# Four places for the stacked queries of an attention kernel, all loaded as the attention begins

### What does this kernel compute?

```python
q_u = (q + pos_bias_u).transpose(0, 2, 1, 3)
q_v = (q + pos_bias_v).transpose(0, 2, 1, 3)
matrix_bd = jnp.matmul(q_v, p.transpose(0, 1, 3, 2))
matrix_bd = rel_shift(matrix_bd)[:, :, :, :T] * scale
scores = jnp.matmul(q_u, k.transpose(0, 1, 3, 2)) * scale + matrix_bd
attn = jax.nn.softmax(scores.astype(jnp.float32), axis=-1).astype(x.dtype)
out = jnp.matmul(attn, v)
```

### What was edited?

`q_stack` gets four places, one for each pair. The queries of head 4 are loaded ahead of the first store of raw scores, and those of heads 5, 6 and 7 after the stores of chunks 1, 2 and 3; the two waits for a free place and the loads in the later halves go.

```diff
--- before.py
+++ after.py
@@ -22,8 +22,9 @@
 BIAS_ROW = 3
 STEP = 4
 QUERIES, KEYS, RAW = 0, 1, 2
-Q_SLOTS, K_SLOTS, Q_ROWS = 2, 2, 2
-Q_LOADS = (1, 0, 2, 1)
+Q_SLOTS, K_SLOTS, Q_ROWS = 4, 2, 2
+SCRATCH = 512
+Q_LOADS = (1, 0, 1, 1)
 
 
 def wait(engine, semaphore, value):
@@ -873,6 +874,7 @@
     LAST_ADDED = tuple(range(WHOLE + 1, WHOLE + QUARTERS + 1))
     MOMENTS_BESIDE = (N - 3, N - 1)
     PROJECT_BESIDE = (N - 5, N - 3, N + 3)
+    QUERIES_AFTER = {1: 5, 2: 6, 3: 7}
     KEYS_OF = (PARTS, s.T - PARTS)
     OUT_ROWS = (((0, s.TT),), ((0, 112), (112, s.T - s.TT)))
     with ExitStack() as ctx:
@@ -1062,13 +1064,14 @@
                   .then_inc(bd_loaded[half % BUFFERS][part], 16)
 
             def load_queries(head):
-                wait(sp, raw_ready, 2 * s.GROUPS * (head // 2 - Q_SLOTS + 1))
-                wait(sp, q_turned, s.PAIRS * (head // 2 - Q_SLOTS + 1))
                 load_stack(sp, s, q_stack, parts, QUERIES, QUERY_SLOTS, head, q_loaded)
 
 
+            load_queries(4)
             for c in range(CHUNKS * HALVES):
                 store_raw(c)
+                if c in QUERIES_AFTER:
+                    load_queries(QUERIES_AFTER[c])
                 half, late = divmod(c, CHUNKS)
                 if c == CHUNKS:
                     load_bd(0, 0)
@@ -1078,9 +1081,6 @@
                 elif late and half >= 1:
                     if half > 1:
                         load_bd(half - 1, 0)
-                    pair, rest = divmod(half, 4)
-                    if pair and rest in (1, 2) and 2 * pair + rest + 1 < s.H:
-                        load_queries(2 * pair + rest + 1)
             load_bd(HALVES - 2, 1)
             load_bd(HALVES - 1, 0)
             load_bd(HALVES - 1, 1)
@@ -1464,7 +1464,7 @@
     from concourse import mybir as _mybir
     from concourse.bass_utils import run_bass_kernel_spmd as _run
 
-    nc = _bacc.Bacc("TRN2", target_bir_lowering=False, num_devices=CORES)
+    nc = _bacc.Bacc("TRN2", target_bir_lowering=False, num_devices=CORES, dynamic_dma_scratch_size=SCRATCH)
     x = _np.ascontiguousarray(inputs["x"])
     own = x.shape[0] // CORES
     steps, width = x.shape[1], x.shape[2]
```

### What did one profiled run look like?

One profiled execution on the slowest core, in us unless ns is written; L12 is line 12 of the kernel. 1 busy time (PEld: TensorE's weight loads), 2 busy tenths in 40 slices (PEclk: granted clock), 3 DMA queues, 4 the chain that ended last, 5 costly groups with the idle time before them and its releaser, 6 DMA issues. The chain is left out here.

```text
span 301.9 us, 5616 instructions; the slowest of 8 cores (297.0 to 301.9 us)
## 1 busy us (share of the span) xinstructions
PE 274.3 (91%) x1768; PEld 201.6 (67%) x1768; DVE 217.1 (72%) x599; ACT 165.9 (55%) x476; POOL 106.5 (35%) x129
## 2 busy tenths in 40 slices
PE   1999999999999999669998999999899989999980
PEld 1887978888888888544574666666566656666750
DVE  3579699999954003396666267978897979998864
ACT  2352740213030002359565678898989898957762
POOL 8300000013000000331191277565956595655510
PEclk9999999999999999958997558999999999999995
DMA  7981925521000000000389998999999999993013
GB/s 170 296 264 31 314 78 211 197 85 32 5 0 1 2 0 0 1 2 0 123 220 263 242 314 247 274 331 338 299 294 315 341 315 284 286 282 127 1 47 92
DMA packets 40949, 50.75 MB, mean 168 GB/s; under 512 B 2904, under 2 KB 38584, under 8 KB 39992
## 3 DMA queue, kind: packets, MB, share of 16 engines
q1 hardware_dynamic: 40396, 50.14, 55.7%
q10 hardware_dynamic: 524, 0.25, 0.4%
HBM read 28.35 MB, written 18.86 MB: 156 GB/s over the span
## 5 line engine op out<-in xcount | busy, mean ns | idle before, releaser
L1118 POOL TENSOR_TENSOR e_sb<-e_sb,inverse 128x504 f32<-128x504 f32 x64 | 65.6, 1029 | 51.8 <-DVE inverse L1347 51.6
L348 PE MATMUL gram_p<-x_parts 128*128 128x512 f32 (+1 forms) x312 | 77.7, 357 | 0.0
L1290 ACT ACTIVATE e_sb<-x_neg,neg_max 128x252 f32<-128x252 f32 x128 | 63.9, 507 | 16.3 <-DVE neg_max L1358 13.6
L348 PEld LDWEIGHTS gram_p<-x_parts 128*128 128x128 f32 x312 | 58.4, 188 | 10.6 <-issue 1.3
L1358 DVE CUSTOM_DVE_ANT_0 x_neg<-s_p,bd 128x252 f32<-128x252 f32 x128 | 48.1, 414 | 10.8 <-DMA bd<-scratch_scores 6.8
L999 DVE COPY e_t<-e_p 128x512 f32<-128x512 f32 x56 | 38.3, 685 | 12.7 <-PE o_p L1219 10.8
L1201 PE MATMUL e_p<-ident,e_sb 128*128 128x128 f32 x256 | 43.5, 295 | 3.6 <-POOL e_sb L1118 1.9
L1219 PE MATMUL o_p<-e_t,v_sb 128*32 128x128 f32 x512 | 41.6, 285 | 0.2 <-ACT e_t L999 0.2
L1276 ACT ACTIVATE raw_sb<-raw_p 128x272 f32<-128x272 f32 x110 | 37.3, 394 | 7.7 <-PE raw_p L1138 7.7
L351 PE MATMUL gram_p<-x_parts 128*128 128x512 f32 x104 | 41.1, 395 | 0.0
L1201 PEld LDWEIGHTS e_p<-ident,e_sb 128*128 128x128 f32 x256 | 29.5, 147 | 14.6 <-issue 5.5
(11 more groups left out here) (179 smaller groups left out, 349.5 us busy)
## 6 DMA issues: line engine op xcount, KB each, us to landing
scratch_scores<-raw_sb SPq DMA_DIRECT2D x32, 544.0 KB, 6.1
bd<-scratch_scores SPq DMA_DIRECT2D x32, 504.0 KB, 7.6
x_raw<-in_x_chunks SPq DMA_DIRECT2D x4, 1536.0 KB, 7.1
q_stack<-parts SPq DMA_DIRECT2D x18, 128.0 KB, 5.9
x_raw<-in_x_chunks SPq DMA_DIRECT2D x2, 768.0 KB, 8.3
x_raw<-in_x_chunks SPq DMA_DIRECT2D x1, 1280.0 KB, 12.2
x_in<-in_x_own SPq DMA_DIRECT2D x4, 256.0 KB, 8.0
p_stack<-pos_parts SPq DMA_DIRECT2D x24, 32.0 KB, 1.8
```

The source lines that it names most:

```text
L348: nc.tensor.matmul(gram_p[bank][:, 0:2 * lags * s.D], high, data[:, t + lag:t + lag + lags, :, :].rearrange("p t a c -> p (t a c)"), start ...
L1118: nc.gpsimd.tensor_tensor(data, data, inverse[:, n % E_SLOTS, :].unsqueeze(2).to_broadcast([s.TT, 2, s.T]), ALU.mult).then_inc(normed, 1)
L1290: nc.scalar.activation(e_sb[:, n % E_SLOTS, a, 0:s.T], x_neg[:, n % 2, a, :], ACT.Exp, scale=-1.0, bias=neg_max[:, n % 2, a:a + 1], accum_ ...
```

### How fast was the old version?

| what | value |
|---|---|
| time, median of 3 | 304.08 us (303.4 to 304.46) |
| the profiled execution's own time | 303.71 us |
| its span on the slowest core, core 1 | 301.9 us |
| spans of the eight cores | 297.0 to 301.9 us |
| granted TensorE clock, mean of core 1 | 0.938 |
| busy: PE, DVE, ACT, POOL | 91%, 72%, 55%, 35% |
| DMA: bytes, mean rate | 50.75 MB, 168 GB/s |
| `q_stack<-parts` | 18 transfers of 128 KB, 5.9 us to landing |
| `scratch_scores<-raw_sb` | 32 transfers of 544 KB, 6.1 us |
| `bd<-scratch_scores` | 32 transfers of 504 KB, 7.6 us |

### What did the forecast say?

The prediction took TensorE's steps to bound most of the attention and a store-and-load chain its start. It added 2.5 us of delay to 304.08 us and subtracted 0.3 us: about 306.3 us, range 303.8 to 309.0 us.

### What happened to the run time?

Slower: a run takes 1.5% more time than it did.

The changed kernel is slower: its time over that of the kernel before is 1.0147, with a 95% interval of 1.0095 to 1.0200, which on 304.08 us is 4.5 us (2.9 to 6.1). The medians of four executions each are 309.91 us (307.86 to 314.41) and 304.27 us (303.4 to 304.74). In some executions one die of the chip, four of its cores, ran longer at a lower granted clock; they are left out of the ratios (of the changed kernel the one of 314.41 us), and where an experiment has none or too few others, the spans of undisturbed cores are compared instead.

A forecast was written before the change was run, and what follows sets the result against it.

The forecast's parts named there:

- the start is bound by a chain of a store and a load, and the rest by TensorE: Attention stage: VectorE waits 6.8 us for loads of shifted scores, 5.3 us of it in the start; elsewhere TensorE's steps bind.
- the loads bring about 2.5 us of delay: Start of the attention: four moved query loads delay the load of scores that ends the 3.87 us wait by 2.5 us.
- 3 us of free DMA time: From 145 to 155 us the DMA engines are busy 68%, so about 3 us are free to hide part of the loads.
- it can't be made up at half clock: From 165 to 175 us TensorE runs at clock 0.50, so it has no way to make up the start's delay.
- the steady part gives back 0.3 us: Later halves without the four loads: only 1.5 us of VectorE's waits for scores lie there, so an estimated 0.3 us returns.
- the prediction's sum: Whole kernel: 304.08 + 2.5 - 0.3 = about 306.3 us.
- The strongest way to the other side: Idle DMA stretches swallow all four loads, the steady part loses 1.5 us of waits: about 302.6 us; faster by over 0.3%: 0.15.
- the bigger clear costs nothing: The larger clear on GpSimd lies in an idle stretch of it; nothing was counted for it.

### Why was the prediction right about the direction and low on the size?

**The main cause.** The change moved four query loads, 1.57 MB, from a stretch where VectorE hardly waits for a transfer (1.5 us in all on core 1) into the first 17 us of the attention, where each step waits for a store and a load of scores, and SyncE issues all of them in order into one queue. The first load of scores was issued 2.8 us later in the mean of the cores (15.7 us behind the first query transfer instead of 12.8), the 9th of the 128 additions of scores, the first that needs the third load of scores, came 4.4 us later, and the time rose by 1.47%, 4.5 us. On core 1 that first load, once issued, landed in 6.9 us, and in 6.8 us before: it was late because SyncE was issuing query loads when the stores it needs had landed. With the loads put back to the later halves, and all else of the change kept, the additions stood where they had been and the time was 304.66 us, a ratio of 1.0066 (1.0029 to 1.0102). That remainder is not explained. With the loads left out and all else of the change kept (heads 4 to 7 then work on cleared values), the ratio was 0.9964 (0.9929 to 1.0000), clear of the changed kernel's 1.0147 (1.0095 to 1.0200). The mean spans of the eight cores were 304.1 us with the change; on another chip they were 299.5 us with the loads put back, 297.5 us with them left out and 298.6 us before. On the chip of the first comparison one execution of the kernel before has 299.4 us.

**That the start is bound by a chain of a store and a load, and the rest by TensorE: right for the start.** On core 1 VectorE waited 10.2 us for loads of scores in the changed kernel, 8.9 us of it at the first and the ninth addition; before it was 6.8 us, 5.3 us of it there. That the rest hardly waits for loads of scores fits TensorE as its limit, but no run tested that.

**That the loads bring about 2.5 us of delay: the mechanism right, this term too small.** It measured 4.4 us at the 9th addition and 5.0 us at the 17th; on core 1, whose lines it read, the 9th came 3.6 us late. Two steps made it small. The first counted 3 us of free DMA time from a share of 68% over ten microseconds. The engines do take up bytes there (198 to 229 GB/s on core 1), but in the next ten microseconds they move less than before, 180 for 220 GB/s, and the transfers that should fill them are issued late, the first load of scores at 158.86 us instead of 155.84. A free share helps only a load whose place in the queue falls into the gap. The second left out SyncE: between the stores, an issue of queries took 1.2 us in the mean on core 1, against 0.65 us each in the row of six before the attention. That isn't so behind every transfer: nine of them in a row behind the third load of scores took 0.65 us each too. With 1/16 of the bytes, 1.8 us of the 4.4 us remained; with all the bytes in a third of the issues the 9th addition came 6.1 us late. So the bytes suffice without the many issues, and the issues have a smaller price of their own; the runs don't split the delay into a share of each. In the Trainium skill, DMA: Bandwidth & Descriptors, section Issuing engines are not separate DMA queues, the sequencer's time to start a transfer is usually small beside the transfer. Here it was not: three issues of 128 KB took 4.03 us, where 384 KB take 1.3 us at 300 GB/s, an estimate from the 298 to 308 GB/s that core 1 moved from 165 to 185 us.

**That it can't be made up at half clock: mostly right.** TensorE was at half clock (a granted clock of 0.50, the level of 1.2 GHz) for about 15 us of the stretch from 155 to 190 us in the mean of the cores, and about 10 us before (worked out from the granted clock of that stretch). Meanwhile the delay went from 4.4 to 5.0 us. Later a part did come back: 2.9 us were left at the 81st addition.

**That the steady part gives back 0.3 us: too low.** It gave back about 1.4 us between the 33rd and the 81st addition (4.3 to 2.9 us). A run with these loads left out altogether had a ratio of 0.9964 (0.9929 to 1.0000) and mean core spans 1.1 us shorter, so at their old place the loads cost about 1 us, and 2.0 us against the kernel with the loads put back, which has the same four places. The prediction took what they cost from a sum over VectorE's waits, and there such a cost doesn't show. This miss and the one on the delay partly cancel: in a second trace of the changed kernel, with no fall of the clock late in the run, the last addition came 3.1 us late on cores 0 to 3 (142.7 us for 139.6), where the prediction's sum added 2.2 us. The time of the slowest core rose by 4.5 us (2.9 to 6.1), and in the first trace the fall of the clock told below is part of it.

**The strongest way to the other side, that gaps swallow the loads: refuted.** Even with three of the four loads moved behind the third load of scores, the 9th addition was nearly on time (29.1 us against 28.7) and the 33rd 4.9 us late, at 310.75 us, ratio 1.0195 (1.012 to 1.027). Neither of the two places tried in the first 22 us of the attention had gaps for them.

**That the bigger clear costs nothing: not settled.** It took 6.97 us instead of 3.53 us in GpSimd's idle time, and the attention began within 0.2 us of where it had (143.1 against 143.0 us). With the loads left out the larger clear and the four places were still there, and the time was no longer than before (0.9964), so together they cost no more than the loads at their old place gave back. But the kernel with the loads put back stood at a ratio of 1.0066, and nothing shows which part of the change that belongs to.

**What was not forecast: a late fall of the clock.** The slowest core of the profiled execution was core 6, whose start wasn't delayed (first addition at 162.96 us, before at 162.87). Its stretches in the changed kernel, us busy and instructions of TensorE, its weight loads, VectorE, ScalarE and GpSimd, then clock, DMA share and GB/s:

```profile
260.00:265.00 5.00, 4.87 (x46) 3.23 (x42) 3.63 (x16) 3.52 (x14) 2.66 (x3) 1.00 1.01 315
265.00:270.00 5.00, 3.39 (x18) 2.19 (x18) 4.87 (x20) 2.25 (x9) 2.48 (x3) 0.70 0.94 261
270.00:275.00 5.00, 5.00 (x28) 3.33 (x28) 2.53 (x10) 2.17 (x8) 2.05 (x2) 0.50 0.85 218
275.00:280.00 5.00, 5.00 (x19) 2.48 (x17) 1.76 (x9) 1.08 (x4) 1.03 (x1) 0.50 0.03 11
```

TensorE stood idle 1.74 us before a transpose at 266.61 us, and the clock went to half until about 280 us. Two other cores had a short fall of this kind, and the three make 1.4 of the 1.8 us by which the mean delay grows from 2.9 us at the 81st addition to 4.7 at the end. The longest core without such a fall had a span of 305.3 us, 3.4 over the longest of the kernel before (301.9). In a second trace of the changed kernel no core had it, and on cores 0 to 3 the delay at the start was there all the same and the mean span 303.1 us against 298.6 (in the median of seven executions), so it is not needed for the slowdown. Whether the change makes it more frequent is open: 5 of 40 cores had it in the five traces with the loads early, and in the three with the loads late or left out none of 24.

### What carries over to other kernels?

Before moving transfers "to the beginning", look for the first one that somebody waits for and count what would lie ahead of it in the same queue, both the bytes and the issuing engine's time. A mean DMA share under 100% over ten microseconds was no free room here, where the stretch is a chain of dependent transfers. If a load is needed only tens of microseconds later, the place for it is where the timeline shows hardly anybody waiting for a transfer, even if the engines look fuller there: in the full steady part the loads cost 1 to 2 us, and in the emptier start 4.5 us more than there.

### What did the runs show of the hardware?

An issue of a transfer isn't of constant cost to SyncE. On core 1 it took 0.65 us each in a row of six before the attention, 0.7 to 1.05 us for 8 KB each between the stores, 0.96 to 1.34 us for 128 KB each between the stores, but 0.65 us each for nine of 128 KB behind the third load of scores, and 0.53 to 2.99 us for single ones of 384 KB. With the query loads in four issues instead of twelve, the first load of scores was issued 1.3 us sooner behind the same bytes, and the first addition came only 0.2 us sooner (21.8 for 22.0 us, cores 0 to 3).

A busy share of the DMA engines near 1 does not fix what they move: on core 1 of the kernel before it was 244 GB/s at a share of 0.96 (165 to 175 us) and 313 GB/s at 1.05 (175 to 185 us).
